# A Mamba decoder layer on eight cores: one context load in two pieces of partitions, a new hand-written order, ten drives on GpSimd, one copy on VectorE

## Chip, cores and metric

The kernel runs on one Trainium2 chip, on all 8 cores. Each core computes one of the 8 sequences of the batch alone; nothing is exchanged between cores, but they read their inputs from the same memory at the same time. The metric is the device time of the slowest core in microseconds (us), lower is better. Everything is in float32.

## What is computed

One decoder layer on x (112 rows of 1024) with a context of 375 rows of 1024, per core:

```python
x = x + ssm(layernorm(x))                      # a state-space block, 2048 channels, 16 states
x = x + cross_attention(layernorm(x), ctx)     # softmax(x ctx^T) ctx
x = x + router(layernorm(x))                   # top 8 of 64, mixes expert biases
# ssm(h):
proj = h @ W_in.T ; x, gate = split(proj)      # 2 x 2048 columns
x = silu(conv4(x)) ; ts, B, C = rms(x @ W_x.T) # 64 + 16 + 16 columns
dt = softplus(ts @ W_dt.T + b_dt)
state = state * exp(dt * A) + (dt * x) * B     # over the 112 steps, per channel and state
y = sum over states (state * C) + x * D
return (y * silu(gate)) @ W_out.T
```

## The kernel before

Channels lie on the 128 partitions, in 16 tiles. W_in is loaded as 32 tiles of 512 KB (16 for x, 16 for the gate) and W_out as 16 more, through a ring of 11 slots `wr`; SyncE issues all of them in order (`load_tile`, L311) and waits with `w_used` until TensorE has used the tile whose slot it wants. Behind the first W_out tile (`CONTEXT_AT`) it issues the context: `kv` (L340, 375 rows laid as 125 partitions x 3 x 1024 in one DMA), then its transpose `kT` (L341, 128 partitions), router weights `rw`, `rb`, expert biases `eb`, and only then the other W_out tiles.

The recurrence is cut into 32 units q of 8 states x 112 steps of one channel tile, four units to two tiles. A unit passes five steps. (1) ScalarE writes the decays exp(dt*A) of the next unit into PSUM, eight instructions (`decays`, L512), with a copy of dt ahead in some units (L508). (2) The drive (dt*x)*B is one product of 128 x 896, by VectorE (`drive`, L889) or, in the units of `BY_POOL`, by GpSimd (L396); GpSimd makes its own dt*x (`pool_inputs`, L382), which ScalarE copies to PSUM for VectorE (`u_copy`, L496). (3) VectorE runs the scan (`scan`, L900). (4) GpSimd multiplies the states with C (L409, called hc(q) here). (5) TensorE adds the eight products into the bank Y (`sum_states`, L593). `drv` has 4 buffers and `h` has 5, so scan(q) needs sum(q-5).

After a pair of tiles, ScalarE copies Y out (`y_rows`, L523), TensorE turns it back (`y_back`), VectorE multiplies with the gate (`gated`, L877, v(g) here), and TensorE takes it through W_out (`out_tile`, L697, each tile in two halves) into the banks `shared`. Before all that, GpSimd's first hc(0) needs rows 0 to 3 of C, which TensorE broadcasts into PSUM and ScalarE copies to SBUF (L559, semaphore `c0_copied`).

What stands beside the units on each engine is written out by hand in dictionaries at the top: TensorE's gate halves, dt tiles, turns, sums and out halves (`GATE_PE`, `DT_PE`, `BACK_PE`, `SUM_PE`, `OUT_PE`), ScalarE's parts of softplus, gate, rows, u copies and context means (`SOFT_ACT`, `LOG_ACT`, `GATE_ACT`, `ROWS_ACT`, `U_ACT`, `KMEAN_ACT`), VectorE's step sizes, silu gates and gated products (`STEP_DVE`, L865; `GATE_DVE`, L870; `GATED_DVE`), GpSimd's drives and inputs (`POOL_DRIVES`, `INPUT_POOL`). A key is a unit and quarter; each engine works its list in order, so only the sequence on an engine counts, not the number of the key. GpSimd has nine drives before: 1, 4, 8, 10, 13, 18, 22, 24, 26.

`context_mean` (L531) sums a third of kv on ScalarE; the 375 means travel through memory to all partitions, and GpSimd adds them to kT (L419) behind its last unit. Behind the last unit come attention and router, mostly one dependent chain.

Of the kernel before, what the change touches and what calls it, by code (L numbers as in the profile page):

```python
# [53 lines left out]
CONTEXT_AT = 2 * NI  # L54

# [25 lines left out]
GATE_PE = {0: [4], 0.5: [5, 6, 7], 0.75: [8, 9], 2.5: [10, 11], 3.75: [12], 4.5: [13], 5.25: [14, 15, 16, 17, 18], 6: [19], 8: [20], 8.75: [21], 9.5: [22], 10.25: [23], 11: [24], 11.25: [25], 11.75: [26], 12.25: [27], 13.75: [28], 14.25: [29], 15: [30, 31]}  # L81
DT_PE = {1.75: 2, 8.25: 3, 11.5: 4}
OUT_PE = {16.25: [0, 1], 17.75: [2, 3], 18: [4], 20: [5], 20.25: [6], 20.5: [7, 8], 21: [9, 10], 21.5: [11], 22: [12], 23.25: [13], 23.75: [14], 24.75: [15], 25.75: [16], 27.25: [17, 18], 27.5: [19], 27.75: [20], 28.25: [21], 28.5: [22], 28.75: [23], 30.5: [24], 31.25: [25], 31.75: [26], 33.25: [27], 34: [28], 34.5: [29], 35: [30], 35.5: [31]}
BACK_PE = {4.75: 0, 10.25: 1, 15: 2, 17.25: 3, 23.25: 4, 26: 5, 28.75: 6, 31: 7, 34.5: 8}
SUM_PE = {1: 0, 1.25: 1, 2.75: 2, 4.5: 3, 5.75: 4, 7: 5, 7.25: 6, 9.5: 7, 10.5: 8, 10.75: 9, 12.5: 10, 13: 11, 15.25: 12, 15.5: 13, 16: 14, 16.25: 15, 17.25: 16, 18.75: 17, 19.25: 18, 20.5: 19, 24: 20, 24.25: 21, 25.25: 22, 25.5: 23, 27.75: 24, 28: 25, 28.25: 26, 28.5: 27, 29.25: 28, 30: 29, 32.25: 30, 34: 31}
SOFT_ACT = {0: 1, 3.75: 2, 9.75: 3, 13.5: 4}
LOG_ACT = {0.5: 1, 4: 2, 10.75: 3, 15.25: 4}
GATE_ACT = {1.5: 0, 6.75: 1, 11.75: 2, 15.75: 3}
# [12 lines left out]
CONST = {"conv_w": (0, NI * KC), "conv_b": (NI * KC, NI), "a_log": (NI * (KC + 1), NI * NS),
         "d_skip": (NI * (KC + 1 + NS), NI)}
# [967 lines left out]
```

## Time and profile before

| | |
|---|---|
| three runs | 188.0, 180.74, 185.18 us; median 185.18 |
| the profiled execution | 180.84 us |
| its span on the slowest core (core 2) | 178.9 us |
| spans of the eight cores | 173.9 to 178.9 us |
| busy, core 2 | TensorE 90%, VectorE 73%, ScalarE 62%, GpSimd 56% |

The profiled execution takes 1.94 us more than the span of its slowest core (start and end around the first and last instruction). Times below are microseconds from the span's start of the named core, and a row gives start, busy time, engine, line, operation, output and input, count, and in brackets the idle time ahead and what ended it.

### The profile page before, as it was taken

Reading aid. Unit: us, or ns where it says so; the run is one execution under the profiler, and the core shown is the slowest. Engines: PE = TensorE matmul, PEld = TensorE weight load, DVE = VectorE, ACT = ScalarE, POOL = GpSimd, SP = SyncE. Lnnn points to the kernel's source line nnn. Section 1 sums busy time; section 2 is a strip of 40 time slices with the busy share of each in tenths; the row PEclk is TensorE's granted clock in tenths of the full one; section 3 lists DMA queues with packets and bytes.
Section 4 is the critical chain, followed back from the end, with each engine's and each line's share of the span. In section 5 each row is a group of like instructions: output and inputs, shape, how many; then the busy total and the mean of one; then the engine's idle time right before and its main releaser. Section 6 shows DMA issues by size and latency. Waiting matters only on the chain. (4 is left out here: it accounts for less than half of the span.)

```text
span 178.9 us, 3143 instructions; the slowest of 8 cores (173.9 to 178.9 us)
## 1 busy us (share of the span) xinstructions
PE 160.9 (90%) x1096; PEld 131.5 (74%) x1096; DVE 131.1 (73%) x189; ACT 111.5 (62%) x384; POOL 100.1 (56%) x65
## 2 busy tenths in 40 slices
PE   6979999998998699987899864999999999999982
PEld 6879999997997599987889832464666565457871
DVE  5526555443579999999999999990999977525664
ACT  2426333225499997999989999969487740122150
POOL 1000211202168979997999997999787669900000
PEclk9999999999999879999999996599999999999998
DMA  5999999999159999999999689669410000000003
GB/s 129 230 330 323 320 359 338 325 195 324 51 139 145 348 335 327 256 273 210 182 222 225 166 277 331 213 214 266 130 35 8 0 0 0 4 0 0 0 4 103
DMA packets 10239, 32.80 MB, mean 183 GB/s; under 512 B 1512, under 2 KB 2568, under 8 KB 10031
## 3 DMA queue, kind: packets, MB, share of 16 engines
q1 hardware_dynamic: 9840, 32.26, 63.9%
q10 hardware_dynamic: 384, 0.34, 0.6%
q8 instruction: 9, 0.15, 0.4%
q14 instruction: 6, 0.05, 0.2%
HBM read 32.13 MB, written 0.47 MB: 182 GB/s over the span
## 5 line engine op out<-in xcount | busy, mean ns | idle before, releaser
L409 POOL TENSOR_TENSOR h<-h,bc_all 128x896 f32<-128x896 f32 x31 | 64.5, 2095 | 10.2 <-DVE h L900 9.2
L900 DVE TENSOR_TENSOR_SCAN h<-decay,drv 128x896 f32<-128x896 f32 x30 | 59.9, 2011 | 0.7 <-ACT decay L512 0.6
L512 ACT ACTIVATE decay<-decay,a_neg 128x111 f32<-128x111 f32 x220 | 56.8, 351 | 2.8 <-DVE h L900 2.8
L697 PE MATMUL shared<-wr,v 128*112 128x512 f32 x64 | 32.9, 639 | 2.3 <-DMA wr<-w_out 2.2
L617 PE MATMUL shared<-xnT,wr 128*128 128x112 f32 x256 | 32.6, 280 | 0.2 <-DVE dt L865 0.2
L617 PEld LDWEIGHTS shared<-xnT,wr 128*128 128x128 f32 x256 | 31.0, 197 | 0.5 <-DVE dt L865 0.4
L593 PE MATMUL y<-ident,h 128*112 128x128 f32 x240 | 29.7, 274 | 1.3 <-POOL h L409 1.3
L593 PEld LDWEIGHTS y<-ident,h 128*112 128x112 f32 x240 | 26.9, 135 | 5.3 <-issue 3.4
L617 PE MATMUL decay<-xnT,wr 128*128 128x112 f32 x256 | 29.6, 276 | 0.9 <-DMA wr<-w_in 0.9
L617 PEld LDWEIGHTS decay<-xnT,wr 128*128 128x128 f32 x256 | 29.0, 192 | 1.4 <-DMA wr<-w_in 1.1
L841 DVE SCALAR_TENSOR_TENSOR xs<-decay,cst,xs 128x111 f32<-128x111 f32 (+2 forms) x48 | 15.9, 331 | 13.9 <-ACT xs L451 12.6
L368 POOL TENSOR_TENSOR xd<-xs,cst 128x448 f32<-128x448 f32 x4 | 3.7, 933 | 38.3 <-ACT xs L447 38.3
L889 DVE TENSOR_TENSOR drv<-u,bc_all 128x896 f32<-128x896 f32 x22 | 23.5, 1071 | 0.3 <-ACT u L496 0.3
L697 PEld LDWEIGHTS shared<-wr,v 128*112 128x112 f32 x64 | 10.8, 188 | 11.9 <-issue 9.1
L396 POOL TENSOR_TENSOR drv<-u_pool,bc_all 128x896 f32<-128x896 f32 x9 | 18.9, 2099 | 0.9 <-DVE bc_all L929 0.9
L451 ACT ACTIVATE xs<-decay,cst 128x112 f32<-128x112 f32 x16 | 7.1, 443 | 18.3 <-PE decay L617 18.3
L512 ACT ACTIVATE decay<-dt,a_neg 128x111 f32<-128x111 f32 x36 | 11.5, 359 | 0.0
L382 POOL TENSOR_TENSOR u_pool<-dt,xs 128x448 f32<-128x448 f32 (+1 forms) x5 | 4.9, 976 | 6.4 <-DVE dt L865 6.4
L419 POOL TENSOR_TENSOR kT<-kT,kmean_all 128x375 f32<-128x375 f32 x8 | 8.4, 1096 | 0.0
L715 PE MATMUL y<-ident 128*128 128x128 f32 x34 | 6.6, 375 | 1.6 <-POOL ident L361 1.6
L646 PE MATMUL shared<-ts,wdt 128*128 128x112 f32 x32 | 5.6, 321 | 2.2 <-DVE sg L870 2.2
L715 PEld LDWEIGHTS y<-ident 128*128 128x128 f32 x34 | 6.3, 285 | 1.6 <-POOL ident L361 1.6
(140 smaller groups left out, 155.4 us busy)
## 6 DMA issues: line engine op xcount, KB each, us to landing
wr<-w_in SPq DMA_DIRECT2D x31, 512.0 KB, 14.6
wr<-w_out SPq DMA_DIRECT2D x16, 512.0 KB, 18.0
kv<-ctx SPq DMA_DIRECT2D x1, 1500.0 KB
kT<-ctx_t SPq DMA_DIRECT2D x1, 1500.0 KB, 38.3
bc_all<-bc_rows SPq DMA_DIRECT2D x2, 448.0 KB, 7.6
wx<-w_x SPq DMA_DIRECT2D x2, 384.0 KB, 17.7
wr<-w_in SPq DMA_DIRECT2D x2, 256.0 KB, 6.4
wdt<-w_dt SPq DMA_DIRECT2D x1, 512.0 KB
```

The source lines that it names most:

```text
L396: pool.tensor_tensor(drv[:, q % DRIVES, :, :], by_tile(q, u_pool[:, tile // GT % 2, :, :]), by_state(q, 0), ALU.mult).then_inc(pool_drive, 1)
L409: pool.tensor_tensor(hc, hc, by_state(q, 1), ALU.mult).then_inc(hc_done, 1)
L419: pool.tensor_tensor(keys, keys, kmean_all[:, :].rearrange("q (p c) -> q c p", p=SC), ALU.add).then_inc(kT_centred, 1)
L451: act.activation(xs[:, i, :], XB[i % 4][:, 0:L], ACT.Identity, bias=cb[:, i:i + 1], scale=cw[:, i, KC - 1:KC]).then_inc(conv_started, 1)
L512: ins = act.activation(decay[q % DECAYS][:, r, 1:L], src, ACT.Exp, scale=a_neg[:, tile, n0 + r:n0 + r + 1])
L593: return pe.matmul(o, lhsT=i, rhs=ident[0:k, 0:k], start=start, stop=stop, is_transpose=True)
L617: last = pe.matmul(o, lhsT=w[:, k * P:(k + 1) * P], rhs=xnT[:, k, :], start=(k == 0), stop=(k == NK - 1))
L697: last = pe.matmul(OUT[k][0:L, :], lhsT=v[:, t, :], rhs=w[:, k * HALF:(k + 1) * HALF], start=(t == 0), stop=(t == NI - 1))
L715: pe.matmul(o[:, 0:P], lhsT=ident[:, :], rhs=ident[:, :], start=True, stop=True)
L841: dve.scalar_tensor_tensor(xs[:, i, back:L], XB[i % 4][:, 0:L - back], cw[:, i, KC - 1 - back:KC - back], xs[:, i, back:L], ALU.mult, ALU. ...
L889: dve.tensor_tensor(drv[:, q % DRIVES, :, :], by_tile(q, u), by_state(q, 0), ALU.mult).then_inc(drive_done, 1)
L900: dve.tensor_tensor_scan(o, D[q % DECAYS][:, 0:RUNS * L], drv[:, q % DRIVES, :, :].rearrange("p r t -> p (r t)"), 0.0, ALU.mult, ALU.add). ...
```

## The change

The load of kv becomes two DMAs on the same queue, partitions 0 to 111 and 112 to 124, on one semaphore; its consumer waits for both. The first four rows of C are copied from PSUM by VectorE, behind both halves of scan(0), and no longer by ScalarE ahead of decays(1). GpSimd's drives are now 1, 4, 8, 10, 12, 13, 18, 22, 24, 27: unit 12 is added, 26 is given back to VectorE and 27 taken, so VectorE makes 21 whole drives instead of 22. All dictionaries have new keys.

```diff
+KV_ROWS = ((0, 112), (112, SC))
-POOL_DRIVES = {q - LEAD: q for q in (4, 8, 10, 13, 18, 22, 24, 26)}
+POOL_DRIVES = {q - LEAD: q for q in (4, 8, 10, 12, 13, 18, 22, 24, 27)}
-INPUT_POOL = {0: 1, 4: 2, 9: 3, 16: 4}
+INPUT_POOL = {1: 1, 3: 2, 11: 3, 17: 4}
-ROWS_ACT = {5: 0, 10.25: 1, 14.25: 2, 17.25: 3, 22.75: 4, 26.5: 5, 29.75: 6, 30: 7}
+ROWS_ACT = {5.75: 0, 10.5: 1, 14.25: 2, 17.25: 3, 22.25: 4, 25.75: 5, 29: 6, 30.75: 7}
-KMEAN_ACT = {18.5: 0, 19.75: 1, 22.75: 2}
+KMEAN_ACT = {18.5: 0, 19: 1, 22.75: 2}
-STEP_DVE = {1.5: 1, 5: 2, 11.5: 3, 17: 4}
-U_ACT = {2.5: 1, 7: 2, 13.75: 3, 23: 4}
-GATE_DVE = {3.5: 0, 9.5: 1, 13: 2, 17.5: 3}
-GATED_DVE = {6: 0, 11.5: 1, 16: 2, 18.5: 3, 24: 4, 27.5: 5, 30: 6, 31.5: 7}
+STEP_DVE = {1.5: 1, 5: 2, 11.5: 3, 16: 4}
+U_ACT = {2.75: 1, 6.5: 2, 14.25: 3, 23: 4}
+GATE_DVE = {3.5: 0, 8.5: 1, 13: 2, 17.5: 3}
+GATED_DVE = {7.5: 0, 11.5: 1, 15.5: 2, 18.5: 3, 24: 4, 27: 5, 30: 6, 31: 7}
-                    sp.dma_start(kv[:, :, :], ctx.rearrange("(c p) n -> p c n", p=SC)).then_inc(kv_in, 16)
+                    for first, end in KV_ROWS:
+                        sp.dma_start(kv[first:end, :, :], ctx.rearrange("(c p) n -> p c n", p=SC)[first:end]).then_inc(kv_in, 16)
-                    act.wait_ge(kv_in, 16)
+                    act.wait_ge(kv_in, 16 * len(KV_ROWS))
-            act.wait_ge(c0_full, 1)
-            act.copy(state_rows(1, 0), BC[1, 0][:, 0:CHUNK * L]).then_inc(c0_copied, 1)
+            dve.wait_ge(c0_full, 1)
+            dve.tensor_copy(state_rows(1, 0), BC[1, 0][:, 0:CHUNK * L]).then_inc(c0_copied, 1)
```

`GATE_PE`, `DT_PE`, `OUT_PE`, `BACK_PE`, `SUM_PE`, `SOFT_ACT`, `LOG_ACT` and `GATE_ACT` get new keys too. Read as sequences they move these: on TensorE sum(0), back(0), sum(4), dt(3), back(1), gate halves 23 to 26, dt(4), back(2), sum(16), sum(18), back(4) and out halves 15 and 20, each past one to four neighbours; from out half 21 on the sequence is the old one. On ScalarE y_rows(0) goes behind decays(6), y_rows(4) ahead of the second half of decays(23), y_rows(5) ahead of decays(27), y_rows(7) behind all of decays(31); u(1) and u(3) go a quarter or two later, u(2) ahead of decays(8). On VectorE v(0) goes behind scan(6), the silu gate 1 ahead of scan(8), v(2) ahead of scan(15), step(4) ahead of drive(17). On GpSimd the inputs 1 to 4 go behind hc(1), hc(3), hc(11) and hc(17); they stood behind hc(0), hc(4), hc(9) and hc(16).

## Rows read from the trace of the kernel before

**Rows 1.** Cores: span in us and mean granted TensorE clock

```profile
core 0: 174.4 us, clock 0.986
...
core 2: 178.9 us, clock 0.966
```

**Rows 2.** Chain that ended last, core 2: start, us, what

```profile
140.65 1.94 DVE h L900
...
142.66 2.10 POOL h L409
```

**Rows 3.** Timeline of VectorE, core 2

```profile
117.07 3.92 DVE L900 TENSOR_TENSOR_SCAN h<-decay,drv 128x896 f32<-128x896 f32 x2
125.40 0.39 DVE L877 TENSOR_TENSOR v<-y,sg 128x224 f32<-128x224 f32 x1 [4.40 <-PE y L593]
```

**Rows 4.** Timeline of TensorE, core 2, then core 1

```profile
110.11 5.46 PE L697 MATMUL shared<-wr,v 128*112 128x512 f32 x6 [2.25 <-DMA wr<-w_out]
```

```profile
110.03 4.87 PE L697 MATMUL shared<-wr,v 128*112 128x512 f32 x6 [3.63 <-DMA wr<-w_out]
```

**Rows 5.** Timelines of core 0: TensorE, then VectorE

```profile
106.81 2.74 PE L697 MATMUL shared<-wr,v 128*112 128x512 f32 x6
```

```profile
64.77 0.60 DVE L865 SCALAR_TENSOR_TENSOR dt<-shared,soft 128x448 f32<-128x448 f32 x1
...
75.42 2.02 DVE L900 TENSOR_TENSOR_SCAN h<-decay,drv 128x896 f32<-128x896 f32 x1 [0.38 <-ACT decay L512]
...
116.18 3.93 DVE L900 TENSOR_TENSOR_SCAN h<-decay,drv 128x896 f32<-128x896 f32 x2
...
136.08 2.01 DVE L900 TENSOR_TENSOR_SCAN h<-decay,drv 128x896 f32<-128x896 f32 x1
```

**Rows 6.** Windows, core 2: length; busy PE, PEld, DVE, ACT, POOL; PEclk, DMA share, GB/s

```profile
60.00:70.00 10.00, 9.04 (x67) 9.04 (x68) 9.94 (x10) 8.62 (x33) 8.74 (x6) 0.83 1.01 341
70.00:80.00 10.00, 9.38 (x86) 9.21 (x84) 9.27 (x7) 9.94 (x38) 10.00 (x6) 1.00 0.99 270
80.00:90.00 10.00, 8.03 (x70) 7.50 (x68) 10.00 (x10) 9.90 (x35) 8.37 (x5) 1.00 1.02 200
90.00:100.00 10.00, 9.31 (x83) 9.13 (x84) 10.00 (x9) 9.34 (x34) 9.93 (x6) 1.00 1.02 220
...
110.00:113.00 3.00, 2.89 (x4) 1.25 (x5) 3.00 (x3) 3.00 (x12) 2.17 (x2) 0.50 0.88 320
```

**Rows 7.** SyncE's queue, core 2: start, time of the issue

```profile
65.92 0.57 SPq L340 DMA_DIRECT2D kv<-ctx  x1
66.53 9.46 SPq L341 DMA_DIRECT2D kT<-ctx_t  x1
```

**Rows 8.** The page's DMA issues: KB each, median us to landing

```profile
kT<-ctx_t SPq DMA_DIRECT2D x1, 1500.0 KB, 38.3
```

**Rows 9.** The page's groups: busy, mean ns, idle before

```profile
L889 DVE TENSOR_TENSOR drv<-u,bc_all 128x896 f32<-128x896 f32 x22 | 23.5, 1071 | 0.3 <-ACT u L496 0.3
L396 POOL TENSOR_TENSOR drv<-u_pool,bc_all 128x896 f32<-128x896 f32 x9 | 18.9, 2099 | 0.9 <-DVE bc_all L929 0.9
```

**Rows 10.** Timeline of all engines, core 2, around scan(0)

```profile
47.19 0.62 DVE L915 COPY bc_all<-decay 128x448 f32<-128x448 f32 x1 [1.62 <-PE decay L654]
...
53.04 2.08 POOL L409 TENSOR_TENSOR h<-h,bc_all 128x896 f32<-128x896 f32 x1 [0.89 <-DMA bc_all<-bc_rows]
...
54.00 0.39 DVE L865 SCALAR_TENSOR_TENSOR dt<-shared,soft 128x224 f32<-128x224 f32 x1 [1.12 <-ACT soft L475]
```

**Rows 11.** Timeline of GpSimd, core 0

```profile
84.39 1.14 POOL L382 TENSOR_TENSOR u_pool<-dt,xs 128x448 f32<-128x448 f32 x1 [1.62 <-DVE dt L865]
...
112.58 2.09 POOL L396 TENSOR_TENSOR drv<-u_pool,bc_all 128x896 f32<-128x896 f32 x1
...
126.90 10.45 POOL L409 TENSOR_TENSOR h<-h,bc_all 128x896 f32<-128x896 f32 x5
138.18 2.10 POOL L409 TENSOR_TENSOR h<-h,bc_all 128x896 f32<-128x896 f32 x1 [0.82 <-DVE h L900]
```

More of the change, by code:

```diff
@@ L78 @@
 WARM_UP = 12
-GATE_PE = {0: [4], 0.5: [5, 6, 7], 0.75: [8, 9], 2.5: [10, 11], 3.75: [12], 4.5: [13], 5.25: [14, 15, 16, 17, 18], 6: [19], 8: [20], 8.75: [21], 9.5: [22], 10.25: [23], 11: [24], 11.25: [25], 11.75: [26], 12.25: [27], 13.75: [28], 14.25: [29], 15: [30, 31]}
-DT_PE = {1.75: 2, 8.25: 3, 11.5: 4}
-OUT_PE = {16.25: [0, 1], 17.75: [2, 3], 18: [4], 20: [5], 20.25: [6], 20.5: [7, 8], 21: [9, 10], 21.5: [11], 22: [12], 23.25: [13], 23.75: [14], 24.75: [15], 25.75: [16], 27.25: [17, 18], 27.5: [19], 27.75: [20], 28.25: [21], 28.5: [22], 28.75: [23], 30.5: [24], 31.25: [25], 31.75: [26], 33.25: [27], 34: [28], 34.5: [29], 35: [30], 35.5: [31]}
@@ L84 @@
[L84 to L88, printed above, removed]
@@ L89 @@
-ROWS_ACT = {5: 0, 10.25: 1, 14.25: 2, 17.25: 3, 22.75: 4, 26.5: 5, 29.75: 6, 30: 7}
+GATE_PE = {0.5: [4, 5], 0.75: [6, 7, 8], 1: [9], 2.5: [10], 2.75: [11], 4.5: [12], 5: [13, 14, 15], 5.25: [16, 17], 6: [18], 6.25: [19], 8.25: [20], 9.5: [21], 10: [22, 23], 10.5: [24], 11.25: [25], 12.25: [26], 12.75: [27], 14.25: [28], 14.75: [29, 30, 31]}
+DT_PE = {1.75: 2, 8.25: 3, 12.75: 4}
+OUT_PE = {16.5: [0, 1], 17.5: [2, 3, 4], 18.5: [5], 19: [6], 19.75: [7], 21: [8, 9], 21.25: [10], 22.25: [11], 23: [12], 23.5: [13], 24: [14], 25.5: [15], 26.25: [16], 27: [17, 18, 19], 28.25: [20, 21], 28.5: [22], 29: [23], 31: [24], 31.5: [25], 31.75: [26], 33.5: [27], 34: [28], 34.75: [29], 35.25: [30, 31]}
@@ new lines @@
+BACK_PE = {5.5: 0, 10.25: 1, 14.75: 2, 16.75: 3, 22.5: 4, 27: 5, 29: 6, 31.25: 7, 34.75: 8}
+SUM_PE = {1: 0, 1.25: 1, 3: 2, 5: 3, 5.75: 4, 7.25: 5, 7.5: 6, 9.75: 7, 10.75: 8, 12.25: 9, 13: 10, 13.75: 11, 15.25: 12, 15.75: 13, 16: 14, 16.5: 15, 18: 16, 18.5: 17, 19.5: 18, 19.75: 19, 24.25: 20, 24.75: 21, 25: 22, 25.5: 23, 27.5: 24, 28: 25, 28.25: 26, 28.5: 27, 29.25: 28, 29.75: 29, 33.25: 30, 33.75: 31}
+SOFT_ACT = {0: 1, 3.5: 2, 9.75: 3, 13: 4}
+LOG_ACT = {0.5: 1, 4.25: 2, 10: 3, 14.5: 4}
+GATE_ACT = {1.5: 0, 6.75: 1, 11.75: 2, 16: 3}
```

## The prediction

> **What bounds the kernel now.** I read the cores first. They run the same program, yet their spans differ: core 0 takes 174.4 us and core 2, the slowest, 178.9 [rows 1]. The metric is the slowest, so what core 2 has and core 0 has not is worth as much as anything that all have. The chain that ended last comes next: on core 2 it passes from scan(29) on VectorE at 140.65 us to hc(29) on GpSimd at 142.66 [rows 2], and from there TensorE's sum(29) and a fixed tail run to the end. So the place to look at is what sets the end of scan(29) and hc(29). On core 0 the same scan starts at 136.08 [rows 5], on core 2 4.57 us later.
>
> The timelines say where these 4.57 us are. At the pair of scans 22 and 23 core 2 is at 117.07 and core 0 at 116.18 [rows 3, 5], so 0.89 us was there from the start. Then VectorE of core 2 stands idle for 4.40 us before v(4), waiting for TensorE, which core 0, as far as its scan(29), does not [rows 3, 5]. The stall costs net 4.57 - 0.89 = 3.7 us. Why is TensorE late? Its out matmuls began only at 110.11, after a wait of 2.25 us for a W_out tile, and six of them took 5.46 us where core 0's six took 2.74 [rows 4, 5]: the granted clock is 0.50 in that stretch, which is 1.2 of 2.4 GHz [rows 6], after TensorE had been idle for the DMA. The clock so adds 2.7 us to the 2.25 us. Core 1 waited 3.63 us for the same tile and paid the clock as well [rows 4].
>
> Why is the tile late? The DMA moved 341 GB/s from 60 to 70 us, while only weights were under way. With the context under way it fell to 270, 200 and 220 GB/s in the three stretches to 100 us, although the DMA engines' busy share stays about full [rows 6]. kT took 38.3 us from its issue to landing [rows 8], and SyncE was held for 9.46 us in its issue, directly behind kv [rows 7]. W_out tiles 1 on are queued behind it. That is the first bound.
>
> The second holds on all cores. In core 0's steady stretch VectorE, ScalarE and GpSimd all are nearly full: VectorE waited 0.38 us for decays(8) on core 0 [rows 5] and 0.3 us for u(2), on core 2 as the page has it [rows 9]; GpSimd runs from 112.58 to hc(29) with a break of 0.82 us only [rows 11].
>
> **The kv load in two pieces.** It adds one issue on SyncE, 0.57 us by kv's own row [rows 7], ahead of kT; SyncE is at that point held by the backlog anyway (the 9.46 us), and if that cover were gone kT and all behind it would be 0.57 us later. What it takes away no row shows by itself, so I bound it. From 70 to 100 us the queues moved 2.70 + 2.00 + 2.20 = 6.9 MB [rows 6]. At the 341 GB/s of the row before, these are 20.2 us instead of 30, so everything behind the context would land up to 9.8 us earlier. At the other end nothing changes, and with the extra issue it is 0.57 us later. I take the middle, some 5 us, because kT and rw may have a rate of their own below that of the weights. The need is 3.63 us, the longest wait of the rows [rows 4]; it is covered from there on, and more earliness earns nothing, as W_out tiles then wait for their slots. So the 3.7 us of core 2 go as a whole: the wait, and the slow clock behind it. Late next on core 2 is nothing of DMA; it becomes a core like core 0, 0.89 us later.
>
> Rates alone do not say why they fell. The Trainium skill (DMA: Bandwidth & Descriptors, section Why a DMA increments its semaphore by 16 and not by 1) says that a DMA from such a queue is spread over the largest number up to 16 that divides its outermost size: 125 partitions go to 5 engines, 112 to 16, 13 to 13. An estimate by it, with 341/16 GB/s for an engine: 300 KB on each of five engines are 14.4 us, 1.5 MB on sixteen are 4.5 us, 9.9 us saved, which is my upper end. That the rate fell just when kv went out agrees with it.
>
> **The C copy.** A copy of this shape from PSUM took VectorE 0.62 us [rows 10]. Behind the second half of scan(0) VectorE is idle for 1.12 us, from 52.88 to 54.00, until ScalarE's logarithm lets step(1) go [rows 10]; the copy lies in that gap and costs VectorE nothing. Without the gap it would be 0.62 us. hc(0) starts behind the copy, at 53.5 instead of 53.04 [rows 10], and GpSimd's 0.45 us vanish before hc(1), which waits for scan(1). ScalarE gains nothing: its decays(1) wait for a clearing that VectorE does only behind the first half scan. Bounds: 0.6 us lost to 0.1 us gained; I take 0.
>
> **The tenth drive.** VectorE loses one drive: 1.07 us less [rows 9]. GpSimd gains one: 2.10 us more [rows 9]. On GpSimd it goes where it waited 1.62 us for step(3) ahead of the inputs 3 [rows 11]; the inputs now come behind hc(11), two products later. Unit 26 against 27 moves no work, but scan(26) no longer waits for GpSimd.
>
> Whether the shorter VectorE list arrives depends on GpSimd, so I lay its list end to end for core 0. Its inputs 2 now stand behind hc(3) and wait for step(2), which ends at 64.77 + 0.60 = 65.37 [rows 5]. Then come, up to hc(29), the products hc(4) to hc(28), 25 of them, and drives 8, 10, 12, 13, 18, 22, 24 and 27, eight, and three inputs of 1.1 us (1.14 less some overlap) [rows 11]. The twelve instructions between 112.58 and 126.90 + 10.45 took 24.8 us, 2.06 each [rows 11]. The sum is 33 x 2.06 + 3 x 1.1 = 71.4, so hc(29) can start at 136.8 at best, where it started at 138.18 [rows 11]: GpSimd allows 1.4 us. VectorE would allow more: 1.07 for the drive and 0.3 + 0.38 for the two waits [rows 5, 9], 1.8 us.
>
> **The other moves.** y_rows(0) behind decays(6) gives TensorE longer for sum(3), so that ScalarE comes earlier to decays(8), and u(2) ahead of decays(8) ends VectorE's 0.3 us; both are in the 1.8 above. y_rows(4) and (5) ahead of decays put a wait for TensorE's sums in front of decays(23) and (27); queued behind are those decays, and for them scans 23 and 27 wait. With W_out in time, TensorE is not late there. y_rows(7) behind decays(31) removes a wait ahead of the last scan, but TensorE is the chain from sum(29) on, with the same order of sums and out halves, so nothing comes of it. The gate halves, dt tiles and sums that change places cost what they cost before; their bounds are half a microsecond either way. GpSimd's limit is 1.4 us; a list with three engines this full will lose some of it to waits, and at worst a moved wait costs as much as 1.5 us. I take 1.0 us gained.
>
> **The sum.** Core 2: 178.9 - 3.7 - 1.0 = 174.2 us of span. Around the span lie 1.94 us. That gives 176.2 us against 180.84 of the same execution, 2.6% less. It has to be set beside the runs shown: their lowest is 180.74, equal to the profiled one, and their median 185.18 is 4.3 us above it.
>
> **Rivals.** *The load heals, the order gives nothing (GpSimd becomes the bound).* For it: GpSimd has only 0.82 us of break from 112.58 on [rows 11] and gets 2.10 us more. Against it: it had 1.62 us idle just where the drive goes. Then 178.9 - 3.7 + 1.94 = 177.1, to 178.5 if 1.4 us are lost.
>
> *The split moves no faster.* The kv bytes may be slow for where they come from rather than for their shape; kT's 38.3 us include its own slow rows. Then the stall stays and only the order counts: 178.9 - 1.0 + 1.94 = 179.8. The Trainium skill has a sentence for this side too (same page, Rules for kernel authors): of two transfers to disjoint partition halves, "don't bother", as they serialize over the same engines. By that rule the split would buy nothing, and the result is this rival's; that the rate fell below that of ordinary tiles by a third speaks against it here, and I give it one chance in eight.
>
> *Slower: the tenth drive sits in front of scan(12) and later ones.* drive(12) is behind hc(9) and inputs 2, which came later; if GpSimd is then two instructions late, VectorE waits 2 x 2.06 = 4.1 us, and all units behind it. With the W_out stall in place as well, 180.84 + 4.1 = 184.9, 2.3% slower; with it healed 181.3. It decides from a lateness of about 3.6 us with the stall, or 7.3 without. Against it: my list has drive(12) end at 65.37 + 1.1 + 9 x 2.06 = 85.0, and scan(12) did not begin before 86.4 on core 0: step(3) had only just ended at 84.39, when the inputs 3 could go [rows 11], and scan(11) of 2.01 us stands between.
>
> *The change does not do what it says* in one point only: if the context is not what made the tiles late, which is the second rival.
>
> **How the numbers follow.** Chances: forecast 0.65, the load alone 0.17, no faster load 0.12, slower mechanism 0.06. What can be told from no change is about 2%, here 3.6 us: faster means below 177.2. The forecast's own range is 174.9 (1.4 us from the order, all cores with core 0's start: 174.4 - 1.4 + 1.94) to 177.2. The load alone lies at that border or above it, so of its chance I count a third as faster, and a little of the forecast's as within. Faster 0.70, same 0.25, slower 0.05. The range goes to 174.0 below. Above, it takes in the 179.8 of the second rival, and it must allow for scatter, since the median shown lies 4.3 us above the profiled time: 176.2 + 4.3 = 180.5; I close it at 181.5.
>
> **What would show it.** In the changed kernel: kT landing well under 38.3 us, and the issue of kT shorter than 9.46 us; 80 to 100 us with more than 220 GB/s at first and less later, when slots are awaited; no wait of TensorE for W_out on any core and no clock of 0.50 around 110 us; spans of the eight cores within about 1.5 us; no 4.40 us before v(4). hc(29) on core 0 between 136.8 and 138.2. The copy between 52.8 and 54.0. The prediction is wrong if kT still needs over 35 us, or if VectorE shows waits for GpSimd's drives, or ScalarE for sums before decays(23), of more than a microsecond together.

## The result, and the profile after

The changed kernel took 184.5 us, median of four executions (184.15 to 188.26); the kernel before, on the same chip, took 182.96 (180.51 to 188.0). By the medians that is 0.8% more. The ratio of the faster executions of each, 184.15 and 184.32 us against 180.51 and 180.74, is 1.02 [1.0156, 1.0244]; all executions of the changed kernel had cores at a lowered clock, as shown below. The prediction said 176.2 us and gave slower 0.05. It was wrong: the time lies outside its range, on the slower side. On other chips and at other hours the same pair of kernels gave 0.985 to 0.991; the experiments below are about how both can be.

The profiled execution took 184.32 us, with a span of 182.5. Cores first: span in us and mean granted TensorE clock, of the changed kernel. They answer to [rows 1].

```profile
core 0: 172.9 us, clock 0.985
core 1: 174.6 us, clock 0.979
core 2: 181.8 us, clock 0.923
core 3: 182.5 us, clock 0.911
core 4: 180.6 us, clock 0.929
core 5: 180.8 us, clock 0.924
core 6: 172.9 us, clock 0.991
core 7: 173.8 us, clock 0.988
```

There are two kinds of core. Cores 0 and 6 end at 172.9 us, 1.5 us ahead of the 174.4 of core 0 before. Cores 2 to 5 need 8 to 10 us more, in pairs (2 and 3, 4 and 5), and in those the granted clock is lower.

The edit to the loads did what the step said. The changed kernel's DMA issues on the page (KB each, median us to landing), which answer to [rows 8]:

```profile
wr<-w_out SPq DMA_DIRECT2D x16, 512.0 KB, 10.8
kT<-ctx_t SPq DMA_DIRECT2D x1, 1500.0 KB, 22.3
```

And SyncE's queue on core 3 (start, time of the issue), which answers to [rows 7]:

```profile
66.33 1.01 SPq L342 DMA_DIRECT2D kv<-ctx  x2
67.39 0.54 SPq L343 DMA_DIRECT2D kT<-ctx_t  x1
```

kT landed 22.3 us after its issue instead of 38.3 (over all profiles of this document, 20.2 to 27.6 us with 112 and 13 partitions and 38.3 to 41.9 with 125), and its issue held SyncE for 0.54 us instead of 9.46. TensorE waited for W_out on no core. So the wait of [rows 4] and the slow clock behind it are gone, and the loss is elsewhere.

The windows of core 3, the slowest (length; busy PE, PEld, DVE, ACT, POOL; granted clock, DMA share, GB/s), which answer to [rows 6]:

```profile
70.00:80.00 10.00, 9.52 (x87) 9.31 (x86) 8.80 (x8) 8.70 (x32) 9.99 (x6) 1.00 1.06 234
80.00:90.00 10.00, 9.36 (x84) 9.04 (x82) 9.43 (x8) 9.90 (x35) 10.00 (x6) 1.00 0.98 234
90.00:100.00 10.00, 8.89 (x79) 8.68 (x79) 9.69 (x9) 9.97 (x38) 10.00 (x7) 1.00 1.02 359
...
115.00:120.00 5.00, 5.00 (x16) 2.26 (x15) 5.00 (x4) 5.00 (x19) 5.00 (x3) 0.96 0.40 120
120.00:125.00 5.00, 5.00 (x23) 3.13 (x22) 4.92 (x5) 5.00 (x21) 5.00 (x4) 0.81 0.31 96
150.00:155.00 5.00, 5.00 (x16) 2.33 (x15) 1.02 (x3) 0.27 (x1) 4.84 (x5) 0.81 0.00 0
170.00:175.00 5.00, 5.00 (x42) 4.89 (x41) 3.03 (x10) 1.84 (x6) 0.00 (x0) 0.81 0.01 3
```

And of core 6, in the same kernel:

```profile
115.00:120.00 5.00, 5.00 (x16) 2.14 (x15) 5.00 (x5) 5.00 (x19) 5.00 (x4) 1.00 0.65 207
120.00:125.00 5.00, 3.93 (x35) 3.45 (x33) 4.94 (x4) 4.72 (x20) 5.00 (x3) 1.00 0.01 2
150.00:155.00 5.00, 5.00 (x20) 2.87 (x20) 1.45 (x5) 0.93 (x3) 0.90 (x1) 1.00 0.00 0
```

On core 3 the granted clock falls from 1.00 to 0.81 of 2.4 GHz at 119 us and is never given back, to the end, over 60 us. Core 6 has 1.00 in each of these stretches. The work in them is the same, as TensorE's timelines show, first core 3:

```profile
119.69 3.33 PE L697 MATMUL shared<-wr,v 128*112 128x512 f32 x6
...
151.85 3.33 PE L697 MATMUL shared<-wr,v 128*112 128x512 f32 x6
```

then core 6:

```profile
117.28 2.74 PE L697 MATMUL shared<-wr,v 128*112 128x512 f32 x6
...
146.40 2.74 PE L697 MATMUL shared<-wr,v 128*112 128x512 f32 x6
```

The same six matmuls take 3.33 us against 2.74, a ratio of 0.82. Core 3 was 119.69 - 117.28 = 2.4 us behind when its clock fell and is 9.6 us behind at its end. So 7.2 of the 9.6 us came at the lowered clock, and the rest was there before. Of the 7.2 us, 2.4 are lost up to scan(31), which starts at 145.71 us on core 3 and at 140.95 on core 6, and 4.8 in the attention and router behind it (36.8 against 31.95 us). I call a pair of cores that goes at 0.81 from some point to the end *held*. In the four executions, 9 of 16 pairs were held (by the cores' spans and clocks), and at least two in each. In the profiled execution of the kernel before no core was; two of its four took 185.18 and 188.0 us.

Last, the small things on core 0, where nothing is held. GpSimd's timeline, which answers to [rows 11]:

```profile
128.15 8.20 POOL L411 TENSOR_TENSOR h<-h,bc_all 128x896 f32<-128x896 f32 x4
136.54 2.10 POOL L411 TENSOR_TENSOR h<-h,bc_all 128x896 f32<-128x896 f32 x1 [0.19 <-DVE h L900]
```

and the timeline of all engines around the C copy, which answers to [rows 10]:

```profile
51.79 0.60 DVE L947 COPY bc_all<-y 128x448 f32<-128x448 f32 x1
52.88 2.08 POOL L411 TENSOR_TENSOR h<-h,bc_all 128x896 f32<-128x896 f32 x1 [1.72 <-DMA bc_all<-bc_rows]
53.02 0.39 DVE L865 SCALAR_TENSOR_TENSOR dt<-shared,soft 128x224 f32<-128x224 f32 x1 [0.63 <-ACT soft L477]
```

hc(29) starts at 136.54 instead of 138.18, and what ended the last 0.19 us of idle time before it is VectorE. The copy lies in front of a wait of 0.63 us that VectorE has all the same. The rows of [rows 10] are core 2's; on core 0 hc(0) had started at 52.15 us before, and on core 2 it starts at 53.45 now, where it had 53.04.

### The profile page after: what moved, and what is told of

It reads as the page before. It is cut to its first block, busy times and chain, and to the rows that moved or that the text cites. A ratio compares the mean times of both kernels' runs of the same rounds, so it can differ in the third digit from the quotient of the medians.

```text
span 182.5 us, 3144 instructions; the slowest of 8 cores (172.9 to 182.5 us)
## 1 busy us (share of the span) xinstructions
PE 168.1 (92%) x1096; PEld 137.6 (75%) x1096; DVE 131.0 (72%) x189; ACT 111.2 (61%) x383; POOL 101.8 (56%) x66
## 4 chain that ended last, share of the span: by engine, by line
PE 52%; ACT 15%; DVE 13%; issue 7%; POOL 5%; DMA 5%; SPq 1%; DVEq 0%; ACTq 0%; POOLq 0%
PE shared L697 14%; PE decay L617 14%; ACT decay L514 10%; PE y L593 7%; DVE h L900 5%; DMA wr<-w_in 5%; PE decay L771 4%; POOL h L411 3%; DVE drv L889 2%; PE decay L593 2%; PE y L784 2%; PE y L631 2%; PE shared L646 1%; POOL drv L398 1%; PE shared L708 1%
## 5 line engine op out<-in xcount | busy, mean ns | idle before, releaser
L514 ACT ACTIVATE decay<-decay,a_neg 128x111 f32<-128x111 f32 x220 | 57.4, 360 | 1.7 <-DVE h L900 1.7
L697 PE MATMUL shared<-wr,v 128*112 128x512 f32 x64 | 33.9, 662 | 0.7 <-DVE sg L870 0.7
L593 PE MATMUL y<-ident,h 128*112 128x128 f32 x240 | 32.1, 288 | 2.5 <-POOL h L411 2.5
L617 PE MATMUL shared<-xnT,wr 128*128 128x112 f32 x256 | 33.4, 284 | 0.2 <-DVE dt L865 0.2
L593 PEld LDWEIGHTS y<-ident,h 128*112 128x112 f32 x240 | 28.8, 141 | 5.0 <-POOL h L411 3.4
L617 PEld LDWEIGHTS shared<-xnT,wr 128*128 128x128 f32 x256 | 31.8, 201 | 0.5 <-DVE dt L865 0.4
L889 DVE TENSOR_TENSOR drv<-u,bc_all 128x896 f32<-128x896 f32 x21 | 22.4, 1069 | 0.0
L398 POOL TENSOR_TENSOR drv<-u_pool,bc_all 128x896 f32<-128x896 f32 x10 | 21.0, 2104 | 1.0 <-DVE bc_all L929 0.9
L435 ACT COPY xnT<-decay 128x224 f32<-128x224 f32 (+1 forms) x4 | 1.5, 394 | 11.8 <-PE decay L593 11.8
L510 ACT COPY decay<-dt 128x112 f32<-128x112 f32 x18 | 5.1, 285 | 3.9 <-DVE h L900 2.1
## 6 DMA issues: line engine op xcount, KB each, us to landing
kT<-ctx_t SPq DMA_DIRECT2D x1, 1500.0 KB, 22.3
```

The source lines that it names most:

```text
L398: pool.tensor_tensor(drv[:, q % DRIVES, :, :], by_tile(q, u_pool[:, tile // GT % 2, :, :]), by_state(q, 0), ALU.mult).then_inc(pool_drive, 1)
L514: ins = act.activation(decay[q % DECAYS][:, r, 1:L], src, ACT.Exp, scale=a_neg[:, tile, n0 + r:n0 + r + 1])
L593: return pe.matmul(o, lhsT=i, rhs=ident[0:k, 0:k], start=start, stop=stop, is_transpose=True)
L617: last = pe.matmul(o, lhsT=w[:, k * P:(k + 1) * P], rhs=xnT[:, k, :], start=(k == 0), stop=(k == NK - 1))
L697: last = pe.matmul(OUT[k][0:L, :], lhsT=v[:, t, :], rhs=w[:, k * HALF:(k + 1) * HALF], start=(t == 0), stop=(t == NI - 1))
L889: dve.tensor_tensor(drv[:, q % DRIVES, :, :], by_tile(q, u), by_state(q, 0), ALU.mult).then_inc(drive_done, 1)
```

## The experiments

Two questions: what are the parts worth where no pair is held, and what holds a pair. For the second I had two theories. *The load*: with no wait for W_out, TensorE's out matmuls of 512 columns come densely on all cores at once, at 115 to 123 us, and that takes the clock; then the changed kernel makes its own loss. *The place*: a condition of the chip or the hour, that meets both kernels alike. The clock's falls were dated in some expectations from records that start earlier than the span (112, and 113 to 116 us); in the windows of the span they are at 117 to 123 us. Ratios are to the kernel before in the same series; its medians there were 180.33, 180.38, 180.27, 180.93 and 185.88 us. The fourth series ran on a second chip, the other four on one and the same.

**Series 1: the kernel before, its two halves, and both.** The first is unchanged:

> The kernel before once more, to see how often its own cores run at a clock near 0.92 for the rest of the span, as four of eight cores did in the changed kernel from about 112 us. If that lowered clock is an accident of executions (theory A), it shows here in as many runs as in the changed kernel, with slow cores at 180 to 183 us. If the change brings it on (theories B and C), at least 3 of 5 runs here have no core below a mean clock of 0.95, and the slowest core lies at 178 to 180 us because of its wait for W_out.

It gave 179.58 us, ratio 0.9972 [0.9935, 1.0009]: two copies of one kernel agree within 0.3%.

The kv load alone:

```diff
-                    sp.dma_start(kv[:, :, :], ctx.rearrange("(c p) n -> p c n", p=SC)).then_inc(kv_in, 16)
+                    for first, end in KV_ROWS:
+                        sp.dma_start(kv[first:end, :, :], ctx.rearrange("(c p) n -> p c n", p=SC)[first:end]).then_inc(kv_in, 16)
...
-                    act.wait_ge(kv_in, 16)
+                    act.wait_ge(kv_in, 16 * len(KV_ROWS))
```

> The context load in two pieces, all else as before. kT lands in about 23 us instead of 38 and no core waits for W_out. Theory B (the gap in TensorE's work that the late W_out tile left on some cores was what kept the clock up, so the load alone brings the lowered clock): at least half of the runs have two or more cores below 0.94, time 183 to 185 us. Theory C (the new order brings it): every core at 174 to 176 us, time 176 to 177.5 us. Theory A: as often as in the kernel before.

178.16 us, 0.9892 [0.9846, 0.9937]. kT landed after 25.3 us and no core waited for W_out.

All else of the change, without it:

```diff
-KV_ROWS = ((0, 112), (112, SC))
+KV_ROWS = ((0, SC),)
```

> The new order, the tenth drive and the copy on VectorE, with the context in one DMA of 125 partitions. Theory B: the W_out waits of 2 to 4 us stay on some cores, clock above 0.95 on all cores in most runs, 179 to 181 us. Theory C: lowered clock near 0.92 on two or more cores in most runs, 183 to 185 us. Undisturbed cores end 1 to 1.8 us before those of the kernel before.

180.47 us, 1.001 [0.9976, 1.0045]. The waits of TensorE on its core 0 (total, times, longest) show why:

```profile
PE shared L697 <- DMA wr<-w_out: 5.0, 1, 5.0
```

Seven of its eight cores waited for W_out, 0.4 to 5.0 us, and kT needed 38.8 us. A better order behind a late tile earns nothing for the slowest core, though its core 1, which waited for 1.2 us only, ended at 173.8. One of its twelve executions took 197.16 us, with both pairs of one die at mean clocks of 0.81 to 0.83.

The whole change:

> The changed kernel once more on the same chip as the three others. Undisturbed cores at 172.9 to 174.7 us, and by theories B and C two or more cores near a clock of 0.92 and 180 to 183 us in at least four of five runs. By theory A the share of such runs is that of the kernel before.

177.76 us, 0.9848 [0.9793, 0.9903]: the first result did not come back. No pair was held. The profile shows a fall to 0.81 after 115 us, but one that ends. Windows of core 4 of this run (columns as above):

```profile
115.00:120.00 5.00, 5.00 (x14) 2.10 (x13) 5.00 (x4) 5.00 (x20) 5.00 (x4) 1.00 0.57 149
120.00:125.00 5.00, 5.00 (x30) 3.87 (x29) 4.92 (x5) 5.00 (x20) 5.00 (x3) 0.87 0.19 66
125.00:130.00 5.00, 4.32 (x20) 2.44 (x19) 5.00 (x5) 4.45 (x19) 5.00 (x3) 0.95 0.03 12
130.00:135.00 5.00, 4.39 (x29) 3.14 (x28) 5.00 (x4) 4.04 (x17) 5.00 (x4) 1.00 0.07 28
```

The kernel before has such falls too, of 15.1 us on its cores 0 to 3 in this series. In the first profile of the kernel before no core fell to 0.81 at this place. So a fall is not what the change adds, and what needs a cause is that a fall doesn't end.

**Series 2: what the fall needs, and what makes the load fast.** Again the whole change:

> The changed kernel a third time. In the first result four of eight cores fell to a granted clock of 0.81 at about 112 us and stayed there for some 60 us; on the chip of the next four runs such falls began at the same place (113 to 116 us), in the kernel before too, but ended after 4 to 15 us. Theory P (how long the level holds belongs to the chip, not to the kernel): ratio to the kernel before 0.98 to 0.99 where the falls are short, and where they are long both kernels have runs of 184 us and more. Theory B (the change itself brings the long hold): 183 us and more here again while the kernel before has none.

177.65 us, 0.9909 [0.986, 0.9958].

The row of out halves thinned:

```diff
 OUT_PE = {
...
-19.75: [7], 21: [8, 9], 21.25: [10], 22.25: [11], 23: [12], 23.5: [13], 24: [14], 25.5: [15], 26.25: [16],
+19.5: [7], 19.75: [8, 9], 23: [10], 24.25: [11, 12], 24.75: [13, 14], 25: [15], 25.5: [16],
...
```

> The changed kernel with its bursts of W_out halves cut: halves 7 to 16 are placed singly or in pairs between the sums, no burst over three, where five stood in a row. Theory D (the row of dense matmuls 128x512 at 113 us sets off the fall to 0.81): fewer cores of the profile show it there, at most two of eight, the mean clocks rise by 0.01 and the time falls by up to 1.5 us. If it is the load of all engines together, the falls stay, and the time is within 0.5 us of the changed kernel, or longer by up to 1 us where TensorE now waits for ScalarE's copy of Y.

180.65 us, 1.0054 [1.0006, 1.0103].

The out matmuls of tiles 1 to 14 made narrower (this kernel leaves out three quarters of the columns of those tiles):

```diff
+                    n = HALF if t in (0, NI - 1) else P
-                    last = pe.matmul(OUT[k][0:L, :], lhsT=v[:, t, :], rhs=w[:, k * HALF:(k + 1) * HALF],
+                    last = pe.matmul(OUT[k][0:L, 0:n], lhsT=v[:, t, :], rhs=w[:, k * HALF:k * HALF + n],
```

> The changed kernel with W_out halves of tiles 1 to 14 of 128 columns instead of 512, so three quarters of the columns of the state-space block's output lack 14 of 16 tiles. TensorE's load from 101 us on falls by some 0.7 us for each pair of halves. Theory D: no core has a fall to 0.81 after 100 us, in any profile, and the slowest core is within 1.5 us of the fastest; 172 to 175 us. Against it: falls at 113 to 116 us as before.

175.34 us, 0.9804 [0.9732, 0.9876]. In both, no core fell to 0.81 after 100 us. But all eight fell to another level. Windows of core 4 of the kernel with thinned rows:

```profile
115.00:120.00 5.00, 2.00 (x6) 0.43 (x4) 5.00 (x4) 5.00 (x19) 5.00 (x3) 0.88 0.46 144
120.00:125.00 5.00, 4.38 (x13) 3.10 (x14) 4.92 (x6) 5.00 (x22) 5.00 (x3) 0.50 0.00 0
```

and of the one with narrow matmuls:

```profile
115.00:120.00 5.00, 1.08 (x9) 0.87 (x8) 5.00 (x4) 5.00 (x19) 5.00 (x3) 0.83 0.69 213
120.00:125.00 5.00, 4.46 (x21) 4.46 (x22) 4.92 (x6) 5.00 (x22) 5.00 (x4) 0.50 0.00 0
```

TensorE was busy for 2.00 and 1.08 of 5 us, and then its clock stood at 0.50 (1.2 GHz) for 3.4 to 6.8 us. In these two profiles there is no row of wide out matmuls and no fall to 0.81 at this place, but a stretch at 0.50. That the row is what the fall needs fits with this and is not shown: there is one profile of each kernel, the first profile of the kernel before has the row and no fall, and in most profiles of series 1 to 4 cores 4 to 7 fall to 0.81 for 3 to 8 us between 17 and 41 us as well, where no out matmul runs. One of the twelve executions of the thinned kernel took 190.83 us, with both pairs of one die at mean clocks of 0.83 and 0.84, so the row isn't needed for such a long one. Spreading the row costs 3 us against the whole change (180.65 against 177.65); how much of it is the clock's 0.50 and how much the later out matmuls was not separated.

The kv load in two pieces of another size:

```diff
-KV_ROWS = ((0, 112), (112, SC))
+KV_ROWS = ((0, 64), (64, SC))
```

> The changed kernel with kv in two DMAs of 64 and 61 partitions instead of 112 and 13. If two pieces help because there are two, kT lands in about 23 us here too and nothing waits for W_out. If it is what divides the number of partitions (the Trainium skill, DMA: Bandwidth & Descriptors, section Why a DMA increments its semaphore by 16 and not by 1), the piece of 61 goes to one engine: 61 x 12 KB on one engine at about 20 GB/s are 37 us by an estimate, kT lands after 45 us or more, worse than the 38 of one DMA, and TensorE waits 5 us and more for W_out; 185 us and more.

195.86 us in its one execution. SyncE's queue on core 7:

```profile
67.42 29.46 SPq L343 DMA_DIRECT2D kT<-ctx_t  x1
```

and its windows:

```profile
80.00:90.00 10.00, 9.14 (x81) 8.78 (x81) 9.44 (x9) 9.90 (x35) 10.00 (x6) 1.00 0.17 48
90.00:100.00 10.00, 9.32 (x82) 8.69 (x80) 9.52 (x9) 9.90 (x37) 10.00 (x6) 1.00 0.27 72
```

The DMA engines' share falls to 0.17 and the rate to 48 GB/s. In the middle of it the share is that of one engine of sixteen, 0.06:

```profile
85.00:90.00 5.00, 4.78 (x44) 4.60 (x43) 5.00 (x5) 4.94 (x18) 5.00 (x3) 1.00 0.06 25
```

kT landed after 53.6 us, and TensorE waited 19.7 us for W_out. Two pieces as such do not help: the counts decide. The Trainium skill (DMA: Bandwidth & Descriptors, section Why a DMA increments its semaphore by 16 and not by 1) says that the engines used are the largest number up to 16 that divides the outermost size: 61 is prime, so that piece goes to one engine. The share of 0.06 and the 25 GB/s agree with it.

**Series 3: the small edits.** References first, the whole change and the kv load alone:

> The changed kernel once more, as the partner of the next three, and for theory P (a hold of the 0.81 level to the end of the span belongs to a chip or an execution, not to the change): 177 to 178.5 us and 0.985 to 0.991 of the kernel before if the falls from 112 us on are short here too. If this chip holds them, 183 us and more for most executions of both kernels by theory P, for this one alone by theory B.

> Only the context load in two pieces, a second time. If the load alone takes away the W_out waits and the new order takes away part of the falls to 0.81 at 113 us, this is at 0.988 to 0.991 of the kernel before, its profile again shows falls to 0.81 of 4 to 15 us on six cores or more after 110 us, and its fastest core needs 173.5 us or more, against 172.6 to 173.1 for the changed kernel.

177.68 us, 0.986 [0.9816, 0.9904], and 178.5 us, 0.9916 [0.9878, 0.9953].

The drive of unit 12 back on VectorE:

```diff
-POOL_DRIVES = {q - LEAD: q for q in (4, 8, 10, 12, 13, 18, 22, 24, 27)}
+POOL_DRIVES = {q - LEAD: q for q in (4, 8, 10, 13, 18, 22, 24, 27)}
```

> The changed kernel with unit 12's drive back on VectorE, nine on GpSimd. My list of the prediction makes GpSimd the bound from step(2) on, by 33 instructions of 2.06 us; with 32 the bound is VectorE with one drive of 1.07 us more. So the fastest cores should be within 0.5 us of the changed kernel's 172.7 either way, at most 1.0 us later if VectorE's drive counts in full; the slowest core's time moves by under 1 us, ratio to the changed kernel 0.997 to 1.006.

177.1 us, 0.981 [0.9767, 0.9852]. Its fastest core took 172.6 us, the whole change's 172.8. The tenth drive buys nothing.

The C copy back on ScalarE, where the kernel before has it:

```diff
+            act.wait_ge(c0_full, 1)
+            act.copy(state_rows(1, 0), BC[1, 0][:, 0:CHUNK * L]).then_inc(c0_copied, 1)
...
-            dve.wait_ge(c0_full, 1)
-            dve.tensor_copy(state_rows(1, 0), BC[1, 0][:, 0:CHUNK * L]).then_inc(c0_copied, 1)
```

> The changed kernel with the first four rows of C copied by ScalarE ahead of decays(1), as before. The prediction took nothing for this: within 0.3% of the changed kernel, hc(0) 0.4 us earlier on cores whose other rows of C have landed by then. If ScalarE's decays were held by the copy, ratio 1.003 to 1.006.

177.57 us, 0.9833 [0.9786, 0.9879]. hc(0) starts at 52.04 instead of 52.88 on core 0, and the end doesn't notice.

**Series 4, second chip: TensorE's order and the load.** The whole change:

> The changed kernel as partner of the next three. Times of falls are given from the span's start here; in the expectations before they were read some 6 us too early, the falls begin at 118 to 123 us. Theory P (a hold to the end is a matter of the chip or the execution): falls on four cores of about 4 to 5 us, 0.985 to 0.99 of the kernel before. Theory B (the change brings the long hold): some execution at 183 us or more.

178.2 us, 0.9876 [0.9826, 0.9926].

TensorE's five lists (GATE_PE, DT_PE, OUT_PE, BACK_PE and SUM_PE) as before, all else changed; of them the one that places the out halves:

```diff
 OUT_PE = {
...
-19.75: [7], 21: [8, 9], 21.25: [10], 22.25: [11], 23: [12], 23.5: [13], 24: [14], 25.5: [15], 26.25: [16],
+20.5: [7, 8], 21: [9, 10], 21.5: [11], 22: [12], 23.25: [13], 23.75: [14], 24.75: [15], 25.75: [16],
...
```

> The changed kernel with TensorE's old sequence (its five lists as before; the load in two pieces, ten drives, the copy and the other engines' lists as changed). If TensorE's sequence keeps four cores free of the fall to 0.81 (6 W_out halves in a row before, 5 after, and a wait for GpSimd ahead of them), this has falls on seven or eight cores, 15 us long on some, as kv_only had, and 0.990 to 0.995 of the kernel before. If it is the other engines' lists, the falls are as in the changed kernel, and 0.985 to 0.99.

177.83 us, 0.9827 [0.9789, 0.9865]. The profile has the fall on all eight cores, where the whole change's has it on six. Windows of its core 0:

```profile
120.00:125.00 5.00, 5.00 (x25) 3.29 (x24) 4.92 (x6) 5.00 (x22) 5.00 (x4) 0.81 0.10 18
...
130.00:135.00 5.00, 5.00 (x26) 3.29 (x25) 5.00 (x4) 4.20 (x18) 5.00 (x3) 0.82 0.05 3
135.00:140.00 5.00, 5.00 (x31) 3.36 (x29) 3.96 (x4) 3.01 (x13) 4.21 (x3) 1.00 0.00 0
```

Fifteen microseconds at 0.81, and yet its core 0 ended at 174.5: at 1.00 TensorE is not full there (3.93 of 5 us on core 6 from 120 to 125 us, in the first result), so a fall that ends is paid in part or in whole from its idle time.

How much, VectorE's scan(13) and scan(31) show. In the order of the kernel before, first core 2 of the kv load alone, with a fall of 15.1 us between the two scans, then core 3 of the kernel before in its first profile, without one:

```profile
89.45 2.02 DVE L902 TENSOR_TENSOR_SCAN h<-decay,drv 128x896 f32<-128x896 f32 x1
...
142.72 2.03 DVE L902 TENSOR_TENSOR_SCAN decay<-decay,drv 128x896 f32<-128x896 f32 x1 [0.51 <-ACT decay L514]
```

```profile
89.42 2.01 DVE L900 TENSOR_TENSOR_SCAN h<-decay,drv 128x896 f32<-128x896 f32 x1
...
142.73 2.03 DVE L900 TENSOR_TENSOR_SCAN decay<-decay,drv 128x896 f32<-128x896 f32 x1 [0.52 <-ACT decay L512]
```

That is 53.27 us with the fall and 53.31 without: it costs nothing. In the new order a fall of 15.1 us costs something: on the second chip the last 20.4 us up to scan(31) on cores 0 and 1 are 21.7 on core 2, which fell (121.69 to 142.08 us on core 1, 122.01 to 143.68 on core 2). A fall of 4.5 us costs nothing there either, as the next section shows.

Nine out halves in a row, and the same with each issued twice:

```diff
 OUT_PE = {
...
-21.25: [10], 22.25: [11], 23: [12], 23.5: [13], 24: [14], 25.5: [15],
+21.25: [10, 11, 12, 13, 14, 15],
...
```

```diff
-                for k in parts:
+                for k in [k for k in parts for _ in range(2 if 7 <= 2 * t + k <= 15 else 1)]:
```

> The changed kernel with nine W_out halves in a row (7 to 15) ahead of back(4), where five stood. Theory D (the row of dense matmuls sets off the fall): falls on all eight cores by 121 us, longer ones than in the changed kernel, and v(4) some 3 us later: 180 to 183 us. If the row does not matter, falls on four cores as in after_4, and only the 1 to 3 us of the later v(4).

> burst_long with each of these nine halves computed twice, so that half of W_out tiles 3 and all of 4 to 7 count double in the output of the state-space block; TensorE has 18 halves in a row, 15.5 us of 128x512 matmuls from about 112 us. Theory D, and that load decides the hold: falls on all cores from 118 us and a hold of 15 us or more on each, perhaps to the end; 190 us or more. If load does not decide the hold, falls of 4 to 15 us as elsewhere; 187 to 189 us, from TensorE's 8 us more alone.

The second kernel counts these nine products double. The first took 179.29 us, 0.9906 [0.9867, 0.9945]; the second 187.39 in one execution. Both fell on all eight cores, for 15.1 us on 0 to 3 and 4.5 to 8.1 on 4 to 7, and in both profiles the clock came back. With the longer row the longest fall is 15.1 us as before, and no core of the two profiles is held. But one of the nine executions of the first, of 184.17 us, had both pairs of one die at mean clocks of 0.91 to 0.93, where none of the four of the whole change on this chip had, so these runs do not rule out that load adds to the holds.

These are the falls to 0.81 after 100 us in profiles of these series and, in the first row, in the first profile; no core in them was held:

```
kernel              cores that fell   longest, us
before, first       none              0
before, series 1    0 to 5            15.1
order alone         2 to 7            15.1
kv load alone       0 to 7            15.1
whole change        4 to 7            4.7 (4.5 and 4.9 in series 2 and 3)
whole, chip two     2 to 7            15.1
TensorE lists old   0 to 7            15.1
nine in a row       0 to 7            15.1
thinned or narrow   none              0
```

**Series 5, the first of the two chips again, to settle which sum of parts is best:**

> The changed kernel, fifth series. Theory P: 0.985 to 0.99 of the kernel before, with at most one execution in twelve above 182 us; if this chip holds the level, both kernels show it. Theory B: 183 us and more for most executions of this kernel alone.

> The changed kernel with nine drives on GpSimd (12 back on VectorE) and with TensorE's old sequence. Alone, each measured 0.5% under the changed kernel of its own series, within the intervals. If both are real and add, 0.975 to 0.979 of the kernel before, 175.5 to 176.5 us; if they are scatter, 0.982 to 0.989, as the changed kernel.

The second has both TensorE's lists as before and nine drives by GpSimd. This time the chip had the condition of the first result. The kernel before took 185.88 us (median of 11), the whole change 183.87 (of 6), the other 184.13 (of 8). For the whole change the ratio is 1.0326 [1.0056, 1.0595]; it sets held executions of the changed kernel against the two of the kernel before without a held pair, 179.15 and 179.72. Windows of core 4 of the whole change, which was held early:

```profile
50.00:55.00 5.00, 4.84 (x42) 4.65 (x42) 4.21 (x8) 4.40 (x18) 3.55 (x2) 0.97 0.81 168
55.00:60.00 5.00, 4.45 (x33) 4.02 (x31) 5.00 (x4) 4.94 (x18) 3.91 (x4) 0.81 0.93 219
...
170.00:180.00 10.00, 9.43 (x59) 7.86 (x58) 6.20 (x21) 3.16 (x10) 0.00 (x0) 0.81 0.01 2
```

That began at 54 us, long before any out matmul. In the profile of nine_pe_old three pairs were held from 110 us on, some 10 us ahead of the falls of the other series. Its core 2:

```profile
110.00:115.00 5.00, 5.00 (x17) 2.51 (x16) 5.00 (x5) 4.70 (x20) 5.00 (x3) 0.81 0.46 138
```

So a hold is not tied to the row at 115 to 123 us. Counted over all executions of the series, by the spans and clocks of the cores:

```
kernel              pairs held     executions with none   held cores, us
kernel before       10 of 44       2 of 11                182 to 190
whole change        16 of 24       0 of 6                 180 to 185
nine_pe_old         14 of 32       1 of 8 (177.57)        181 to 183
```

The one execution of nine_pe_old without a held pair took 177.57 us, as in the other series. Elsewhere executions over 184 us are rare: 3 of 78 of the kernel before (186.79, 187.68, 190.97), none of 28 of the whole change, and one each of the order alone, the thinned row and nine in a row. In these six both pairs of one die are low together, in the first result and in series 5 often one pair alone.

So each theory is half right. The condition belongs to the place and meets both kernels: 9 of 11 executions of the kernel before had a held pair. Within it the changed kernel has more pairs held, 67% against 23%, and since the metric is the slowest of eight cores, one pair is enough. The executions of one series follow each other, so these shares are of one hour and no law. What of the change raises the share is open: the kv load alone and the order alone never ran in such a condition, and the 14 of 32 of nine_pe_old lies between. The medians of this series do not say slower: 183.87 against 185.88 is 1.1% less, as where nothing is held, since the held pairs of the kernel before are slower too. The two ratios above 1 come from the executions of the kernel before that have no held pair (in the first result by their times alone), of which the changed kernel had none in ten. Whether any kernel is best there is open too.

## Why the prediction was wrong

**What bounds the kernel** was read rightly for a chip without held pairs: the context load delays W_out (undone, 1.001), and its cure is most of the gain (alone, 0.9892 and 0.9916).

**The kv load.** kT at 22.3 us and its issue at 0.54 us are as the step has them, and 64 and 61 partitions show that the counts of the pieces are the cause. Of the rate, 234 GB/s from 80 to 90 us was as expected; 90 to 100 us gave the most, 359, not less. The context is still slower than weights are, but it ends sooner. The rival that the split moves no faster is out, and with it, for these counts, the sentence "don't bother" of the Trainium skill (DMA: Bandwidth & Descriptors, section Rules for kernel authors).

**The step that failed** is this: "Late next on core 2 is nothing of DMA; it becomes a core like core 0, 0.89 us later". It asked what is late next among engines and transfers, and not what clock TensorE is granted there. Core 2 became one at 0.81 for its last 60 us. That term was in neither the sum nor the range nor the rivals. Its size is 7.2 us on core 3; against core 0 cores 2 to 5 are 8 to 10 us later in all. Why a pair is held, and what in the change makes it more frequent, stays open.

There were two signs. The runs shown had a median of 185.18 us beside a profiled 180.84. I took that for scatter and gave the range 4.3 us for it, while the kernel before has two kinds of execution, as series 5 shows by core. And the profile that I worked from was of the kind without held pairs, so nothing of the other stood in my rows.

The Trainium skill (TensorE: Matmul & The Clock Gate, section Part 1: The HAM clock gate) has a limiter that takes the whole die to 13/16 of the clock once three of its cores run dense matmuls, and holds while the load lasts. The level agrees, 0.81. The rest agrees in part: here pairs fell, cores 2 and 3 but not 0 and 1 of one die, most falls ended after 4 to 15 us, and a hold began at 54 us. I had weighed rules on the load and none on the clock.

**The order.** 1.5 us on core 0 against 1.0 predicted: the gain held, and VectorE's wait for u(2) is gone. GpSimd as the limit did not: hc(29) starts at 136.54, 0.3 us ahead of what the list called the best, and the last thing it waited for is VectorE. But the credit went to the wrong edit. The tenth drive, for which the step counts 1.07 us, is worth nothing (0.981 without it, 0.986 with it, overlapping). TensorE's new lists are worth nothing in time either (0.9827 without, 0.9876 with). Above the kv load alone the whole of the order is worth 0.4 to 0.8 us in medians (178.16 to 177.76, 178.5 to 177.68), within the intervals.

**The rivals.** Where no pair is held, the medians of 177.65 to 178.2 us lie in the first rival's place (the load alone, 177.1 to 178.5), which had a chance of 0.17. Its mechanism, GpSimd as the bound that eats the order's gain, is not what core 0 shows; there the order gave what was forecast, and the slowest cores were late before it could show (see the last paragraph of this section). The rival that ends slower, the tenth drive in front of scan(12), did not happen: with the drive back on VectorE nothing is gained beyond the intervals. The slower result came from a mechanism that no rival had.

**The C copy** at nothing was right. Its working, of core 2, held there: hc(0) started at 53.45 against 53.5 predicted. But what it waited for is a DMA, of the other rows of C, and on core 0 it came 0.73 us later than before (52.88 against 52.15).

**The size, without held pairs.** 177.65 to 178.2 us against 176.2, 2.6 to 2.7 us under the kernel before in place of 4.7. The load's term of 3.7 us measured 2.2 and 1.8 us, the order's of 1.0 us 0.4 and 0.8, by the medians. The step that was mis-sized is the same: the slowest core as one like core 0, "0.89 us later". In the profile of series 2 VectorE's scan(5) and scan(31) start as follows, first on core 0, then on core 7, the slowest:

```profile
66.49 2.01 DVE L900 TENSOR_TENSOR_SCAN h<-decay,drv 128x896 f32<-128x896 f32 x1
...
141.17 2.02 DVE L900 TENSOR_TENSOR_SCAN decay<-decay,drv 128x896 f32<-128x896 f32 x1
```

```profile
68.78 2.01 DVE L900 TENSOR_TENSOR_SCAN h<-decay,drv 128x896 f32<-128x896 f32 x1
...
143.41 2.02 DVE L900 TENSOR_TENSOR_SCAN decay<-decay,drv 128x896 f32<-128x896 f32 x1
```

Core 7 is 2.3 us behind at scan(5), 2.2 at scan(31) and 2.3 at the end (175.4 against 173.1 us). Between the two scans it alone fell to 0.81, for 4.5 us, and lost nothing by it. So all of its lateness is older than 69 us, and the prediction had 0.89 us for it. "Spans within about 1.5 us" missed so by 0.8 us. The slowest core of the whole change in series 1, core 1 at 176.5 us, never fell to 0.81. What both have in those early microseconds is the other level of the clock: 0.50 for 6.8 us, core 7 from 48 us on and core 1 from 61 us on, where the cores 0 had it for 3.4 us. What part of the lateness that is, and what made the rest, is open.

## What to carry to other kernels

Count the engines of each DMA from its partition count before anything else: 125 in one piece held a queue of weights for 9.46 us, 112 and 13 for 0.54, 64 and 61 for 29.46. When a wait is taken from all cores at once, ask what clock they will be granted when they all compute, and bring spans and clocks per core of several executions, not of one profile. A low clock is not yet a cost: compare two cores at a point ahead of the fall and at one behind it before charging it. A median far above the profiled time is a second kind of execution until shown otherwise, and it belongs in the rivals with a price.

## What the runs showed of the hardware that was not expected

- The granted clock falls to 0.81 by pairs of cores (0 and 1, 2 and 3, 4 and 5, 6 and 7), and a pair can stay there for 60 us, or from 54 us for 130 us, while its neighbours on the same die have 1.00.
- On one chip at one hour this met 10 of 44 pairs of the kernel before; in the other series 3 of its 78 executions were over 186 us.
- A fall that ends can be free: 15.1 us at 0.81 cost nothing in the old order (53.27 against 53.31 us between two scans) and 1.3 us in the new, and 4.5 us cost nothing. One that lasts to the end cost 7.2 us, 4.8 of them in the attention and router.
- TensorE's work kept denser for longer did not make the fall stay in the one execution of burst_twice (187.39 us).
- With idle time in place of the dense row the clock stood at 0.50 instead of 0.81, and the kernel with the thinned row took 3 us more.
- A load cut into 64 and 61 partitions left one of sixteen DMA engines busy (share 0.06, 25 GB/s) and held the issue of the next load for 29.46 us.
